# Edge sums of a graph layer in four runs of chunks on the array's column quarters

## The chip, the cores and the metric

The kernel runs on one core of a Trainium2 chip. The metric is the device time of one execution in microseconds (us). Before the change it is 3286.42 us, the median of 3 runs (3284.51 to 3290.54).

## The reference

Two graph convolution layers over 6250 nodes with 256 features and 206250 edges (sorted by destination), then a mixture of 8 experts on every node, two of them weighted. All is fp32.

```python
x = x + gnn(layernorm(x), edge_index, edge_weight1, W1, b1, W2, b2)
x = x + moe(layernorm(x)[None], router_w, w1, b1, w2, b2)[0]

# gnn, self loops included; norm = dinv[row] * ew * dinv[col]
def gcn_layer(h, W, b):
    h = h @ W.T + b
    msg = norm * h[row]
    out = segment_sum(msg, col, num_segments=n)
    return relu(out)

# moe: top 2 of softmax(tokens @ router_w.T), renormalised
for e in range(8):
    h = gelu(tokens @ w1[e] + b1[e])
    out = out + combine[:, e:e + 1] * (h @ w2[e] + b2[e])
```

## The kernel before

**Tiling.** Nodes lie in 49 tiles of 128. Edges lie in chunks of 128, one edge per partition, and 11 chunks make a group (GROUP). As the edges are sorted by destination, the destinations of one group lie within a window of 64 nodes (WINDOW). The first 28 tiles of the first layer and the first 33 of the second are summed from gathered edges, in 85 and 100 groups. The other tiles are dense: the kernel builds their block of the adjacency matrix and multiplies it with all 49 tiles of rows.

**One group** (`edge_groups`, lines 1518 to 1608) passes through these steps:
- `sp_indices` (L1536): SyncE loads the group's source indices.
- `pool_gather` (L1544): GpSimd starts 11 indirect gathers, one per chunk, into one of three slots of `ring`. The first 8 (EARLY) count on `s_row`, the last 3 on `s_last`. It waits until the slot's earlier group has been summed.
- `dve_place` (L1553, L1557): VectorE makes, for each edge, a one-hot row of 64 columns times the edge's weight: 11 x 64 = 704 elements per partition.
- `pe_sum` (L1584): TensorE multiplies the one-hots (as weights) with the gathered rows, even chunks into PSUM partitions 0 to 63 of bank 0, odd ones into 64 to 127. Each is an fp32 matmul, which shows as two weight loads and two matmuls: 22 for a group.
- `act_copy` (L1571): ScalarE copies the sums to `sum_rows`.
- `pe_turn` (L1592): TensorE multiplies `sum_rows` with `fold` (two identities on top of each other), which adds the two halves and turns them: 64 columns per half of the features.
- `dve_add` (L1561, L1566): VectorE loads the window's first node into a register (`value_load` of `base_near`), then adds the turned sums to `agg` at that place.

**Who waits for the add.** In the second layer the turned sums lie in bank 0, beside the sums, so `pe_sum` waits for the add of the group before (L1578), and ScalarE waits for it (`wait_added`, L1597) in each round's second part, ahead of the relu L1185. In the first layer a tile's own rows wait for it (L1806). `pe_turn` waits for the add before it in both.

**The first layer** (`first_layer`) has 7 bodies of 12 slots, one group each. Three dense tiles are built in a body, each over four slots: VectorE makes one-hots (L1727, L1730, L1734), TensorE multiplies them (`pe_build`, L1745), ScalarE copies the result into `adjacency` (L1759), in eight batches over slots 0, 1 and 2; in slot 3 TensorE applies the block (L1774 to L1783), with the turn of its group in the middle, once the tile's own rows are loaded. Most of slots 0 and 1 also carry a row of the second table: VectorE's bias (L1833) stands behind the group's add, then ScalarE's row (L1841) and TensorE's transposes of it (L1850).

**The second layer** (`second_layer`, `round_of`, lines 2088 to 2104) has rounds of two groups and one tile through the experts. TensorE's order in a round: sum of group a, transposed combine weights, hidden 2, bias product (L1274), turn of a, expert 1, hidden 3, expert 2, hidden 4, sum of group b, expert 3 (L1305 at 2609.57 below), turn of b, hidden 5, expert 4, hidden 6, transposes of the relu of the next tile (L1191), expert 5, hidden 7, experts 6 and 7, a third of a dense tile (L2070), and the start of the next tile. VectorE: place, bias sum (L1279), expert 0, **add of a**, experts 1 and 2, place, expert 3, **add of b**, expert 4, residual (L1197) and so on; an expert there is L1313. ScalarE: copy of a, combine copy, GELUs 2 to 4 (L1296), copy of b, GELU 5, wait for the add of b, relu of the next tile (L1185), GELUs 6 and 7.

**Setup** (lines 222 to 347). VectorE finds the first and last destination of each group, GpSimd reduces them over the partitions (L272), VectorE derives windows from them and a choice between this path and a general one. In the next stage GpSimd computes `near`, the column of each edge in its window (L460).

## Time and profile before

| | us |
|---|---|
| median of 3 runs | 3286.42 |
| the profiled execution | 3282.17 |
| its span, first to last instruction | 3280.3 |
| TensorE matmuls busy (88% of the span) | 2882.5 |
| VectorE busy (42%) | 1387.4 |
| ScalarE busy (29%) | 961.1 |
| GpSimd busy (66%) | 2154.5 |
| L1584, the groups' sums, busy in all (4070 passes) | 572.8 |
| L1553 and L1557, place operations, busy in all (185 each) | 163.7, 165.2 |
| L1566, adds, busy in all (185) | 53.0 |

Two more lines of the page are of use. The chain of work that ended last is TensorE for 42% of the span, with L1305 11%, L2070 10%, L1286 8% and L1584 8% ahead. TensorE's granted clock over the span has a mean of 0.937 of the full 2.4 GHz. Busy time of an engine counts instructions that do work. Register, branch and semaphore instructions aren't counted, so an engine can be held up by its own queue while the table shows it idle; the views name that "issue". Matmuls overlap in the array, so the length of one is more than the distance to the next.

### The profile page before, as it was taken

The page shows a single profiled execution, that of the slowest core. Times are in us where ns is not written, and L with a number is a line of the kernel's source. Part 1 is how long each engine was busy: PE and PEld are TensorE (multiplying, and loading weights), DVE is VectorE, ACT ScalarE, POOL GpSimd, SP SyncE. Part 2 cuts the span into 40 slices and gives each one's busy share as a digit, 9 for nine tenths or more (in the row PEclk, how much of TensorE's full clock was granted, in tenths as well). Part 3 has the DMA queues.
Part 4 walks back from the last instruction along what each step waited for, and adds up shares of the span by engine and source line. Part 5 has one row for each costly group of instructions (what it writes and reads, how often), then busy time and mean ns, then how long its engine had stood idle before and what let it go on. Part 6 is the DMA issues. An engine that isn't in the chain of part 4 may idle for free.

```text
span 3280.3 us, 60324 instructions
## 1 busy us (share of the span) xinstructions
PE 2882.5 (88%) x21549; PEld 2465.4 (75%) x21549; DVE 1387.4 (42%) x2988; ACT 961.1 (29%) x2017; POOL 2154.5 (66%) x2085
## 2 busy tenths in 40 slices
PE   5949979799797988979659999999999999999998
PEld 4738867687686877868548887878787878787887
DVE  7243545344443554445314443434344343434343
ACT  2422223222222232222103333333333333333333
POOL 3067777767677776777477766666666666666660
PEclk7779989899898998989879999999999999999999
DMA  4144444534455444544564544444444444444430
GB/s 143 56 132 151 144 140 142 187 125 145 130 171 158 130 142 128 181 146 130 175 213 137 155 123 139 123 137 127 136 129 135 129 132 134 128 137 127 141 113 15
DMA packets 198913, 448.25 MB, mean 137 GB/s; under 512 B 65886, under 2 KB 116710, under 8 KB 196066
## 3 DMA queue, kind: packets, MB, share of 16 engines
q0 software_dynamic: 98736, 269.75, 27.4%
q1 hardware_dynamic: 80482, 158.47, 15.1%
q10 hardware_dynamic: 19536, 17.86, 1.6%
q8 instruction: 107, 1.75, 0.2%
q14 instruction: 52, 0.43, 0.0%
HBM read 357.71 MB, written 88.20 MB: 136 GB/s over the span
## 4 chain that ended last, share of the span: by engine, by line
PE 42%; issue 3%; ACT 3%; POOL 2%; DMA 0%; ACTq 0%; DVE 0%; POOLq 0%; DVEq 0%
PE bank L1305 11%; PE bank L2070 10%; PE bank L1286 8%; PE bank L1584 8%; POOL ring L1544 2%; ACT L1243 1%; PE bank L1592 1%; PE bank L1274 1%; ACT hidden L1296 1%; ACT buf_a L1228 1%; ACT small L1243 1%; PE bank L1220 0%; PE bank L1191 0%; PE bank L1265 0%; PE bank L2063 0%
## 5 line engine op out<-in xcount | busy, mean ns | idle before, releaser
L1544 POOL DMA_INDIRECT ring<-table,idx x2035 | 2096.1, 1030 | 896.6 <-issue 592.9
L1584 PE MATMUL bank<-ring,place 128*64 128x256 f32 x4070 | 572.8, 413 | 91.8 <-DMA ring<-table,idx 79.6
L1584 PEld LDWEIGHTS bank<-ring,place 128*64 128x64 f32 x4070 | 323.7, 148 | 290.1 <-issue 145.8
L1783 PE MATMUL bank<-adjacency_tile,rows 128*128 128x128 f32 x4116 | 477.1, 279 | 0.0
L1783 PEld LDWEIGHTS bank<-adjacency_tile,rows 128*128 128x128 f32 x4116 | 473.1, 195 | 0.0
L1305 PE MATMUL bank<-moe_w_sb,hidden 128*128 128x256 f32 x1568 | 417.1, 391 | 55.8 <-ACT hidden L1296 55.7
L1745 PE MATMUL bank<-weights_by_block,source_low_hot 128*128 128x98 f32 x2688 | 367.1, 295 | 58.1 <-ACT adjacency_tile L1759 57.2
L1286 PE MATMUL bank<-buf_a,moe_w_sb 128*128 128x128 f32 x3136 | 414.7, 278 | 0.0
L1571 ACT ACTIVATE sum_rows<-bank 128x256 f32<-128x256 f32 x185 | 71.1, 384 | 1169.1 <-PE bank L1584 1169.1
L1745 PEld LDWEIGHTS bank<-weights_by_block,source_low_hot 128*128 128x128 f32 x2688 | 349.3, 208 | 83.9 <-ACT adjacency_tile L1759 60.0
L1286 PEld LDWEIGHTS bank<-buf_a,moe_w_sb 128*128 128x128 f32 x3136 | 395.2, 193 | 10.5
L2070 PE MATMUL bank<-adjacency_piece,rows 128*128 128x128 f32 x3136 | 359.6, 276 | 0.0
L2070 PEld LDWEIGHTS bank<-adjacency_piece,rows 128*128 128x128 f32 x3136 | 358.0, 193 | 1.8 <-issue 0.2
L1296 ACT ACTIVATE hidden<-bank,moe_b_sb 128x128 f32<-128x128 f32 x784 | 240.3, 365 | 405.0 <-PE bank L1286 404.4
L1305 PEld LDWEIGHTS bank<-moe_w_sb,hidden 128*128 128x128 f32 x1568 | 267.6, 191 | 119.5 <-issue 94.1
L1313 DVE SCALAR_TENSOR_TENSOR buf_a<-bank,small,buf_a 128x256 f32<-128x256 f32 x392 | 189.1, 482 | 293.1 <-PE bank L1305 280.9
L1759 ACT ACTIVATE adjacency_tile<-bank 128x392 f32<-128x392 f32 x336 | 276.1, 856 | 119.7 <-PE bank L1745 92.0
L1566 DVE TENSOR_TENSOR agg<-agg,bank 128x128 f32 x185 | 53.0, 286 | 539.6 <-PE bank L1592 499.1
L1730 DVE TENSOR_TENSOR source_low_hot<-iota,record_fields 128x1024 f32<-128x1024 f32 x170 | 207.2, 1219 | 0.0
L1727 DVE TENSOR_TENSOR source_high_hot<-iota,record_fields 128x392 f32<-128x392 f32 x170 | 96.0, 565 | 206.1 <-PE bank L1745 204.3
L1557 DVE TENSOR_TENSOR place<-place,w_near 128x704 f32<-128x704 f32 x185 | 165.2, 893 | 20.7
L1553 DVE TENSOR_TENSOR place<-iota,near 128x704 f32<-128x704 f32 x185 | 163.7, 885 | 14.5 <-issue 13.6
(199 smaller groups left out, 1910.5 us busy)
## 6 DMA issues: line engine op xcount, KB each, us to landing
adjacency<-adjacency_tile SPq DMA_DIRECT2D x21, 3136.0 KB
adjacency_piece<-adjacency SPq DMA_DIRECT2D x80, 512.0 KB, 4.0
ring<-table,idx POOLq DMA_INDIRECT x2035
adjacency_piece<-adjacency SPq DMA_DIRECT2D x16, 576.0 KB
rows<-in_x SPq DMA_DIRECT2D x7, 896.0 KB, 12.3
table<-rows SPq DMA_DIRECT2D x7, 896.0 KB, 4.1
buf_a<-table SPq DMA_DIRECT2D x49, 128.0 KB
table<-buf_a ACTq DMA_DIRECT2D x49, 128.0 KB, 1.9
```

The lines of the kernel that those rows point to most:

```text
L1286: last = nc.tensor.matmul(hidden_p[e % 2][:, f * P:(f + 1) * P], store.moe_w1_sb[:, e, k, f * P:(f + 1) * P], y_t[:, k * P:(k + 1) * P], s ...
L1296: nc.scalar.activation(hidden[e % 2][:, k * P:(k + 1) * P], hidden_p[e % 2][:, k * P:(k + 1) * P], ACT.Gelu, bias=moe_b1_sb[:, e * HALF + ...
L1305: last = nc.tensor.matmul(expert_p[e % 2], hidden[e % 2][:, f * P:(f + 1) * P], store.moe_w2_sb[:, e, f, :], start=(f == 0), stop=(f == 1))
L1313: nc.vector.scalar_tensor_tensor(total, expert_p[e % 2], comb[:, e:e + 1], total, ALU.mult, ALU.add).then_inc(s_acc, 1)
L1544: nc.gpsimd.indirect_dma_start(ring[:, g.slot * GROUP + c, :], None, table, bass.IndirectOffsetOnAxis(ap=idx[:, layer, g.lane, c:c + 1], a ...
L1557: nc.vector.tensor_tensor(slot, slot, bc(weights[:, bass.ds(c, GROUP)].unsqueeze(2), [P, GROUP, WINDOW]), ALU.mult).then_inc(s_place, 1)
L1584: last = nc.tensor.matmul(bank[0][half:half + WINDOW, 0:D], store.place[:, g.slot, c], ring[:, g.slot * GROUP + c, :], start=(c < 2), stop ...
L1730: nc.vector.tensor_tensor(low_hot[:, k], bc(iota[:].unsqueeze(1), [P, DENSE_BATCH, P]), bc(fields[:, 0, pairs].unsqueeze(2), [P, DENSE_BAT ...
L1745: last = nc.tensor.matmul(bank[6 + side][:, w * 2 * TILES:(w + 1) * 2 * TILES], low_hot[:, b % 2, q], spread_w[:, b % 2, q].rearrange("p o ...
L1759: nc.scalar.activation(adjacency[:, :, nodes].rearrange("p h n -> p n h"), bank[6 + side][:, 0:DENSE_BATCH * TILES].rearrange("p (n h) -> ...
L1783: last = nc.tensor.matmul(apply_p[:, k * P:(k + 1) * P], rows[:, h, k * P:(k + 1) * P], adjacency[:, h, :], start=False, stop=(h == TILES ...
L2070: last = nc.tensor.matmul(dense_p[:, k * P:(k + 1) * P], rows[:, h, k * P:(k + 1) * P], piece[:, p % 3, h - starts[p], :], start=False, st ...
```

## The change

A group's 11 chunks are split into four runs (SUBS) of 3, 3, 3 and 2 chunks (RUN). Each run gets a window of its own, 32 nodes wide, that begins at the run's first destination, and a column quarter of the array: its sums go to PSUM partitions 0, 32, 64 or 96 on. Chunks are gathered and multiplied in the order 0, 3, 6, 9, 1, 4, 7, 10, 2, 5, 8. The one-hots have 32 columns. The turn becomes two 128 x 128 transposes. The add becomes four, each 32 nodes wide, with a register load each, and each waits for the one before it. Semaphore counts of the add are four times as high. In the setup TensorE spreads the runs' first destinations over the partitions with one product, VectorE computes `near` from them (in place of GpSimd) and checks that every edge lies in its run's window. The general path keeps the window of 64.

```diff
@@ -59,6 +59,10 @@
+RUN = 3
+SUBS = -(-GROUP // RUN)
+SUB_WINDOW = P // SUBS
+ORDER_OF_CHUNKS = [c for k in range(RUN) for c in range(k, GROUP, RUN)]
...
@@ -127,7 +131,7 @@
-        base_near = sb("base_near", [P, GROUPS_2], I32)
+        base_near = sb("base_near", [P, GROUPS_2, SUBS], I32)
...
@@ -244,6 +253,15 @@
+            @block.tensor
+            def _(pe):
+
+                pe.wait_ge(s_dst, 1)
+                pe.wait_ge(s_first, 1)
+                firsts = dst_f[:, 0:FAST_CHUNKS].rearrange("p (g c) -> p g c", c=GROUP)[:, :, 0:GROUP:RUN]
+                nc.tensor.matmul(bank[0][:, 0:GROUPS_2 * SUBS].rearrange("p (g r) -> p g r", r=SUBS), first_row[:],
+                                 firsts, start=True, stop=True).then_inc(s_base, 1)
...
@@ -257,18 +275,21 @@
+                nc.gpsimd.memset(first_row[:], 0.0).then_inc(s_chain_g, 1)
+                pool.wait_ge(s_chain_g, 1)
+                nc.gpsimd.memset(first_row[0:1, :], 1.0).then_inc(s_first, 1)
...
-                pool.wait_ge(s_extent, 4)
+                pool.wait_ge(s_extent, 5)
...
@@ -277,6 +298,7 @@
+                dve.sem_inc(s_dst, 1)
...
@@ -293,6 +315,22 @@
+                dve.wait_ge(s_base, 1)
+                nc.vector.tensor_copy(base_sub[:].rearrange("p g r -> p (g r)"), bank[0][:, 0:GROUPS_2 * SUBS])\
+                    .then_inc(s_near, 1)
+                dve.wait_ge(s_near, 1)
+                by_chunk = near[:].rearrange("p (g c) -> p g c", c=GROUP)
+                dst_by_chunk = dst_f[:, 0:FAST_CHUNKS].rearrange("p (g c) -> p g c", c=GROUP)
+                whole = RUN * (SUBS - 1)
+                nc.vector.tensor_tensor(by_chunk[:, :, 0:whole].rearrange("p g (r c) -> p g r c", c=RUN),
+                                        dst_by_chunk[:, :, 0:whole].rearrange("p g (r c) -> p g r c", c=RUN),
+                                        bc(base_sub[:, :, 0:SUBS - 1].unsqueeze(3), [P, GROUPS_2, SUBS - 1, RUN]),
+                                        ALU.subtract).then_inc(s_near, 1)
+                nc.vector.tensor_tensor(by_chunk[:, :, whole:GROUP], dst_by_chunk[:, :, whole:GROUP],
+                                        bc(base_sub[:, :, SUBS - 1:SUBS], [P, GROUPS_2, GROUP - whole]),
+                                        ALU.subtract).then_inc(s_near, 1)
+                dve.wait_ge(s_near, 3)
+                nc.vector.tensor_reduce(extent_flat[:, REACH:REACH + 1], near[:], AX, ALU.max).then_inc(s_extent, 1)
...
@@ -322,8 +360,9 @@
-                          nc.vector.tensor_scalar(base_c[:], base_f[:, 0:GROUPS_2], float(GATHERED_2 * P), None,
-                                                  ALU.min),
+                          nc.vector.tensor_scalar(base_near[:], base_sub[:], float(GATHERED_2 * P), None, ALU.min),
+                          nc.vector.tensor_scalar(slack[:, GROUPS + 3:GROUPS + 4], extent_all_flat[:, REACH:REACH + 1],
+                                                  -1.0, SUB_WINDOW - 0.5, ALU.mult, ALU.add),
...
@@ -457,9 +495,6 @@
-                    nc.gpsimd.tensor_tensor(near[:].rearrange("p (g c) -> p g c", c=GROUP),
-                                            dst_f[:, 0:FAST_CHUNKS].rearrange("p (g c) -> p g c", c=GROUP),
-                                            bc(base_c[:].unsqueeze(2), [P, GROUPS_2, GROUP]), ALU.subtract)
...
@@ -724,12 +759,12 @@
-            k.place = part("place", [P, GROUPS_PER_STEP, GROUP, WINDOW])
+            k.place = part("place", [P, GROUPS_PER_STEP, GROUP, window])
...
@@ -1528,7 +1563,7 @@
-            turned_p = bank[0][:, D:D + HALF * WINDOW] if layer else bank[1][:, 0:HALF * WINDOW]
+            turned_p = bank[0][:, D:2 * D] if layer else bank[1][:, 0:D]
...
@@ -1540,31 +1575,32 @@
-                for c in range(GROUP):
+                for k, c in enumerate(ORDER_OF_CHUNKS):
...
-                        .then_inc(s_row[g.slot] if c < EARLY else s_last[g.slot], 16)
+                        .then_inc(s_row[g.slot] if k < EARLY else s_last[g.slot], 16)
 
...
-                nc.vector.tensor_tensor(slot, bc(iota[:, 0:WINDOW].unsqueeze(1), [P, GROUP, WINDOW]),
-                                        bc(near[:, bass.ds(c, GROUP)].unsqueeze(2), [P, GROUP, WINDOW]),
+                nc.vector.tensor_tensor(slot, bc(iota[:, 0:SUB_WINDOW].unsqueeze(1), [P, GROUP, SUB_WINDOW]),
+                                        bc(near[:, bass.ds(c, GROUP)].unsqueeze(2), [P, GROUP, SUB_WINDOW]),
                                         ALU.is_equal).then_inc(s_eq, 1)
                 dve.wait_ge(s_eq, g.n + 1)
                 nc.vector.tensor_tensor(slot, slot, bc(weights[:, bass.ds(c, GROUP)].unsqueeze(2),
-                                                       [P, GROUP, WINDOW]), ALU.mult).then_inc(s_place, 1)
+                                                       [P, GROUP, SUB_WINDOW]), ALU.mult).then_inc(s_place, 1)
...
             def dve_add(dve, g):
-                first = dve.value_load(base_near[0:1, bass.ds(g.n, 1)], min_val=0, max_val=GATHERED_2 * P)
-
+                firsts = [dve.value_load(base_near[0:1, bass.ds(g.n, 1), r], min_val=0, max_val=GATHERED_2 * P)
+                          for r in range(SUBS)]
                 dve.wait_ge(s_turned, g.n + 1)
-                wait_for(dve, s_add, g.n)
-                window = store.agg[:, :, bass.ds(first, WINDOW)]
-                nc.vector.tensor_tensor(window, window, turned_p.rearrange("p (k n) -> p k n", k=HALF), ALU.add)\
-                    .then_inc(s_add, 1)
+                by_run = turned_p.rearrange("p (k r n) -> p k r n", k=HALF, r=SUBS)
+                for r in range(SUBS):
+                    wait_for(dve, s_add, g.n * SUBS + r)
+                    window = store.agg[:, :, bass.ds(firsts[r], SUB_WINDOW)]
+                    nc.vector.tensor_tensor(window, window, by_run[:, :, r, :], ALU.add).then_inc(s_add, 1)
...
@@ -1575,26 +1611,27 @@
                 pe.wait_ge(s_row[g.slot], g.turn * (16 * EARLY) + 16 * EARLY)
                 if layer:
-                    wait_for(pe, s_add, g.n)
-                for c in range(GROUP):
-                    if c == EARLY:
+                    wait_for(pe, s_add, g.n * SUBS)
+                for k, c in enumerate(ORDER_OF_CHUNKS):
+                    if k == EARLY:
 
                         pe.wait_ge(s_last[g.slot], g.turn * (16 * (GROUP - EARLY)) + 16 * (GROUP - EARLY))
-                    half = (c % 2) * WINDOW
-                    last = nc.tensor.matmul(bank[0][half:half + WINDOW, 0:D], store.place[:, g.slot, c],
-                                            ring[:, g.slot * GROUP + c, :], start=(c < 2), stop=(c >= GROUP - 2))
+                    r = c // RUN * SUB_WINDOW
+                    last = nc.tensor.matmul(bank[0][r:r + SUB_WINDOW, 0:D], store.place[:, g.slot, c],
+                                            ring[:, g.slot * GROUP + c, :], start=(c % RUN == 0),
+                                            stop=(c % RUN == RUN - 1 or c == GROUP - 1), tile_position=(0, r))
                 last.then_inc(s_sum, 1)
 
             def pe_turn(pe, g):
                 pe.wait_ge(s_copy, g.n + 1)
-                wait_for(pe, s_add, g.n)
+                wait_for(pe, s_add, g.n * SUBS)
                 for k in range(HALF):
-                    last = nc.tensor.matmul(turned_p[:, k * WINDOW:(k + 1) * WINDOW],
-                                            store.sum_rows[:, k * P:(k + 1) * P], fold[:], start=True, stop=True)
+                    last = nc.tensor.transpose(turned_p[:, k * P:(k + 1) * P], store.sum_rows[:, k * P:(k + 1) * P],
+                                               ident[:])
                 last.then_inc(s_turned, 1)
 
             def wait_added(eng, n):
-                eng.wait_ge(s_add, n + 1)
+                eng.wait_ge(s_add, n * SUBS + SUBS)
```

## Rows read from the trace of the kernel before

**Rows 1.** The table of stretches: us, busy us and instructions by engine, granted clock, DMA.
```profile
240.00:1602.00 1362.00, 1190.09 (x9289) 1049.10 (x9291) 624.65 (x892) 338.95 (x514) 1008.57 (x914) 0.91 0.46 148
1722.00:3240.00 1518.00, 1436.32 (x10551) 1219.06 (x10550) 613.45 (x1688) 516.33 (x1267) 982.33 (x1019) 1.00 0.44 129
```

**Rows 2.** TensorE's timeline in the second layer: start us, length us, line, operation, count, idle before.
```profile
2597.17 1.13 PE L1305 MATMUL bank<-moe_w_sb,hidden 128*128 128x256 f32 x4 [1.19 <-ACT hidden L1296]
2598.23 2.80 PE L1584 MATMUL bank<-ring,place 128*64 128x256 f32 x22
...
2606.84 2.80 PE L1584 MATMUL bank<-ring,place 128*64 128x256 f32 x22
2609.57 1.13 PE L1305 MATMUL bank<-moe_w_sb,hidden 128*128 128x256 f32 x4
2610.54 0.56 PE L1592 MATMUL bank<-fold,sum_rows 128*128 128x64 f32 x4
...
2613.64 0.38 PE L1191 MATMUL bank<-ident,buf_a 128*128 128x128 f32 x2
...
2630.35 0.87 PE L1584 MATMUL bank<-ring,place 128*64 128x256 f32 x6
```

**Rows 3.** Waits, 240 to 1602 and 1750 to 3230: total us, times, longest.
```profile
PE bank L1774 <- DMA buf_a<-table: 69.5, 6, 12.2
...
POOL ring L1544 <- PE bank L1584: 205.5, 80, 5.6
```

**Rows 4.** TensorE's timeline cut to 2597.0 to 2598.3, and to 2600.3 to 2601.2.
```profile
2598.23 0.44 PE L1584 MATMUL bank<-ring,place 128*64 128x256 f32 x2
...
2600.01 1.03 PE L1584 MATMUL bank<-ring,place 128*64 128x256 f32 x6
```

**Rows 5.** VectorE's timeline in the second layer, 2603 to 2612.
```profile
2603.51 0.48 DVE L1313 SCALAR_TENSOR_TENSOR buf_a<-bank,small,buf_a 128x256 f32<-128x256 f32 x1 [0.23 <-DVE buf_a L1279]
2604.43 0.29 DVE L1566 TENSOR_TENSOR agg<-agg,bank 128x128 f32 x1 [0.43 <-issue]
...
2606.46 0.88 DVE L1553 TENSOR_TENSOR place<-iota,near 128x704 f32<-128x704 f32 x1
2607.46 0.89 DVE L1557 TENSOR_TENSOR place<-place,w_near 128x704 f32<-128x704 f32 x1
2610.74 0.48 DVE L1313 SCALAR_TENSOR_TENSOR buf_a<-bank,small,buf_a 128x256 f32<-128x256 f32 x1 [2.39 <-PE bank L1305]
2611.64 0.29 DVE L1566 TENSOR_TENSOR agg<-agg,bank 128x128 f32 x1 [0.41 <-issue]
```

**Rows 6.** Line 1561, whole run (ns min/median/max, first and last start), then 1143 to 1148.
```profile
L1561 DVEq FUSED_REGOPS  x347: 46/190/203, 201.8 to 3227.4; - x174
L1561 DVEq TENSOR_LOAD <-base_near x185: 299/305/327, 201.5 to 3227.1; - x185
L1561 DVEq SEQ_ASSERT  x185: 23/23/39, 202.1 to 3227.6; - x185
...
L1561 DVEq FUSED_REGOPS  x2: 53/122/190, 1144.8 to 1145.2; - x2
```

**Rows 7.** ScalarE's timeline, 2598 to 2617.
```profile
2612.60 0.41 ACT L1185 ACTIVATE buf_a<-agg 128x256 f32 x1
```

**Rows 8.** Timelines of VectorE and then TensorE in the first layer, 1139 to 1205.
```profile
1146.66 0.28 DVE L1566 TENSOR_TENSOR agg<-agg,bank 128x128 f32 x1
...
1139.18 2.80 PE L1584 MATMUL bank<-ring,place 128*64 128x256 f32 x22
...
1149.64 2.03 PE L1745 MATMUL bank<-weights_by_block,source_low_hot 128*128 128x98 f32 x16 [0.95 <-ACT adjacency_tile L1759]
...
1161.81 3.74 PE L1745 MATMUL bank<-weights_by_block,source_low_hot 128*128 128x98 f32 x16 [2.35 <-ACT adjacency_tile L1759]
```

**Rows 9.** Timelines of VectorE and SyncE's queue in the setup, 0 to 27.
```profile
24.01 0.15 DVE L347 TENSOR_TENSOR choice_i<-slack_min,span_max 128x1 int32<-128x1 f32 x1
...
4.33 20.80 SPq L235 DMA_DIRECT2D rows<-in_x  x7
```

24 lines of the change are left out of this document (14 added, 10 removed).

## Prediction, made before the changed kernel was timed

> **What bounds the kernel now.** I read the table of stretches first. It splits the run in two long parts: the first layer, in which TensorE's matmuls are busy 1190 of 1362 us at a mean granted clock of 0.91, and the second, 1436 of 1518 us at 1.00 [rows 1]. VectorE is busy for less than half of either. So TensorE's order of work sets the time in both, and every microsecond taken from it counts until another engine is late for it.
>
> TensorE's timeline of one round of the second layer shows that order: a round has two group sums (L1584, 22 instructions each, for an fp32 matmul runs in two passes), at 2598.23 and 2606.84, and TensorE hardly waits between them [rows 2]. The next round's first sum starts at 2630.35, 32.12 us later, and the 47 rounds from 1722 us on repeat it. GpSimd's gathers are not the limit there: it waits 205 us for the sums [rows 3]. In the first layer the same table of waits shows 69.5 us of TensorE waiting for a table row from memory, 6 times some 12 us, always ahead of the dense product in a body's first four slots [rows 3]: what a sum gains just before that wait is lost.
>
> **The sum itself.** The 22 passes have 2.80 - 0.38 = 2.42 us from first start to last: 11 steps of 0.22 us [rows 2]. Cut to its opening, the view has two passes at once; cut to its end, six passes from 2600.01 on, which are two pairs and two singles if they fill the steps at 0.22 us: 2600.01 (2), 2600.23 (2), 2600.44, 2600.66 [rows 4]. So the two column halves already run side by side, one chunk on each, and the eleventh chunk's two passes go one behind the other: 12 steps. With four quarters and the order 0, 3, 6, 9, 1, 4, 7, 10, 2, 5, 8 the chunks form rounds of 4, 4 and 3, each of two steps: 6 steps. Gain 6 x 0.22 = **1.3 us per sum**. The bounds are 0 (nothing more runs side by side) and 1.3. The turn goes from four passes in 0.56 us to two transposes, for which the same shape took 0.38 [rows 2]: 0.18 us more. If nobody were late, 1.48 us x 185 groups = 274 us would go. VectorE's one-hot weights become half as wide, 352 elements; (0.88 - 0.29) / (704 - 128) = 1.02 ns per element by two of its rows [rows 5], so two operations save 0.36 us each. They are done long before their sum, so I count nothing for that.
>
> The Trainium skill ("TensorE: Matmul & The Clock Gate", Part 3) says that matmuls on different column groups start some 4 ns apart and overlap, and that three column tiles measured 2.38 times one. The trace agrees for two: by its pairs, 22 passes take 2.42 us where 21 steps one by one would take 4.6.
>
> **What the change adds: VectorE's add.** One register load and one add per group become four of each. The load of a window's start (L1561) is a memory load of 305 ns, register work of 190, an assertion of 23 and, where the address is computed, 46 ns more [rows 6]. With the gaps between them I take 0.72 us from one to the next: in the second layer an add starts 0.92 us behind the operation ahead of it (2603.51 to 2604.43; 2610.74 to 2611.64), although that ended after 0.48 [rows 5], and 0.2 of the 0.92 are the waits and the address of the add. VectorE's queue takes these in order, so three more cost **2.17 us**, between 1.7 (the durations alone, with no gap and no address) and 2.4.
>
> An add of 64 elements is not in the trace. It lies between nothing and the 0.29 us of 128 elements; by 1.02 ns per element it is 0.22, and I take that, as it comes from the row nearest to it. Each add waits for the one before: from the end of one place operation (2606.46 + 0.88) to its dependent at 2607.46 are 0.12 us [rows 5]. Four adds take 4 x 0.22 + 3 x 0.12 = 1.24 us instead of 0.29, up to 1.5 if the wait is an instruction of its own.
>
> **Second layer, one round.** Times run from the start of the first sum (2598.23). Before: first add of group a at 6.20, second sum at 8.61, e3 (the product at 2609.57) at 11.34, VectorE's operation on e3 at 12.51, add of group b at 13.41, ScalarE's relu at 14.37, TensorE's transposes of it at 15.41 [rows 2, 5, 7].
> - After the change VectorE reaches the operation ahead of a's add at 5.28 - 1.3 = 3.98. The first add starts at 3.98 + 0.92 + 2.17 = 7.07 and the last ends at 8.31. The second sum writes the bank that they read, so it waits for all four: TensorE is there at 8.61 - 1.3 - 0.18 = 7.13 and starts at 8.36. A new wait of 1.2 us.
> - e3 starts at 8.36 + 1.43 = 9.79, VectorE's operation on it at 10.96, b's first add at 10.96 + 0.90 + 2.17 = 14.03, and the last ends at 15.27. ScalarE waits for all four adds of b ahead of its relu and, queued behind it, two GELUs. The relu runs from 15.32 to 15.73, TensorE's transposes start at 15.8. TensorE is ready for them at 9.79 + 4.07 - 0.18 = 13.68, so it waits 2.1 us.
> - 15.8 instead of 15.41: **+0.4 us per round, 47 rounds, +18 us.** The gain of 3.0 us per round is more than eaten by two waits. Behind the transposes the chain is as before.
> - With the load at 0.64 (address shared) a round comes to about -0.1; with the longer waits between adds to +0.8: -5 to +38 us.
>
> **First layer.** Here the loads are partly covered: the sequence for the add at 1146.66 begins at 1144.8, when the one-hots ahead of it are still running [rows 6, 8]. In slots 0 and 1 of four, the bias, ScalarE's row and its copy of the next block stand behind the add, and TensorE's third build waits for that copy (0.95 at 1149.64, 2.35 at 1161.81) [rows 8]. From the start of the sum (1139.18 for slot 0; the one-hots follow TensorE's first build, so they move forward by 1.3): loads from 4.3, first add at 4.3 + 4 x 0.72 + 0.1 = 7.25 instead of 7.48, bias 0.95 - 0.23 = +0.7 late, and the slot as well. In slot 1 the one-hots cannot move forward by all of 1.3, as they follow the place operations: +1.0. TensorE then stands still 3 to 5 us in each; a wait of 2.35 is followed by a build of 3.74 us, where others take 2.03 [rows 8], and I add 1.3 for slot 0 (slot 1 has that already). Slots 2 and 3 keep the full 1.48 each. Per four slots 0.7 + 1.0 + 1.3 - 3.0 = 0; the seven slots before the wait for memory lose their gain, 7 x 1.48 = 10. **Together +12 us**, between -20 (no further fall of the clock) and +55.
>
> **Setup.** Four VectorE operations come in ahead of the reduction over partitions: a copy of 400 elements, subtractions of 900 and 200, a maximum over 1100. 2600 elements x 1.02 ns, and 4 x 0.16 us that an operation takes besides (0.29 less 128 elements [rows 5]), are 3.3 us. Before, VectorE ended at 24.16, and SyncE issued its loads until 25.13 [rows 9], so 1 us hides: +2. GpSimd loses an operation that nobody on the path waits for. TensorE's one product and GpSimd's two fills lie under the load of dst.
>
> **The sum.** The profiled execution took 3282.2 us, 3280.3 of them its span. 3282 + 2 + 12 + 18 = 3314. The median of the three runs, 3286.4, is 4 us above that execution, so I predict **3318 us**.
>
> **Rivals.**
> 1. *The forecast*: the register loads and adds take back all of the gain. Chance 0.55; alone it ranges from 3275 to 3380 by the bounds above (0.38 slower, 0.08 the same, 0.09 faster).
> 2. *The gain arrives* (the side of faster). If VectorE's loads run into each other, no add is late. Breaking even needs 0.65 us per load. At half the price, 0.36, a round loses 2 x 3 x 0.36 = 2.2 us of waits and ends at -1.8, 47 rounds -84, with some 50 in the first layer: 3150; with the loads free, 3286 less 141, less 78 x 1.48 = 115 (all but the seven slots): about 3030. For it: only one load in a row has been seen on this queue. Against it: the 0.92 us above, in which VectorE had nothing else to do. Chance 0.20.
> 3. *The sums don't get shorter.* If matmuls start strictly in program order and a chunk's two passes stand behind each other in it, then the second pass of each chunk holds up the next quarter and there are 12 steps however many quarters. Against it: the sum begins with a pair and ends with two singles [rows 4], which that order wouldn't give. Price 1.3 x (94 + 85) = 233: 3550. Chance 0.08. The Trainium skill (same page and Part) says that matmuls are in strict order of start and end, which is this rule.
> 4. *The clock falls in the second layer too.* It stands at 1.00 there [rows 1], with waits of TensorE no longer than 1.2 us; I foresee 2.1 at one place, and 2.35 was followed by half clock in the first layer. It decides from where my 2.1 comes out as long as that 2.35. A build lost 1.7 us by it [rows 8]; in two rounds of three that is +53: 3370. Chance 0.17.
>
> **How the numbers follow.** 3318 is the likeliest case's. The range of 8 in 10 goes from 3215 (half of rival 2 lies below) to 3420 (rival 3 lies above). Slower 0.38 + 0.08 + 0.17 = 0.63, same 0.08, faster 0.09 + 0.20 = 0.29; 0.2% is about what a measurement can tell.
>
> **What would show it.** L1584's passes should span 1.1 us from first to last start (2.4 if rival 3 holds). L1561 should show 740 memory loads, and the add's first start 3.1 us behind VectorE's operation ahead of it (0.9 to 2 for rival 2). TensorE should wait 1.2 us ahead of every second sum and 2.1 ahead of L1191's transposes in each round, with relu L1185 following the add. The round from sum to sum should be 32.5 instead of 32.1 us. The clock of the second layer tells of rival 4. If the round is under 31.5 us, the price of the loads was wrong.

## The result, and the profile of the changed kernel

The changed kernel takes **3424.67 us** (median of four runs, 3421.09 to 3426.11) where the kernel before takes 3285.55: a ratio of 1.042, with a 95% interval of 1.041 to 1.044. I had predicted 3318 us with a range of 3215 to 3420. The sign was right, the size was not: 139 us were lost where I foresaw 32, and the result lies just above the range. The profiled execution took 3424.3 us, 3422.7 of them its span, 142 more than the span before.

The table of stretches, cut at the changed kernel's own stages; columns as in [rows 1]:

```profile
240.00:1666.00 1426.00, 1127.62 (x9153) 989.48 (x9151) 623.45 (x1141) 341.06 (x518) 986.83 (x917) 0.86 0.45 142
1788.00:3382.00 1594.00, 1344.70 (x10372) 1143.03 (x10371) 597.21 (x1975) 516.28 (x1271) 965.70 (x1018) 0.97 0.42 123
```

TensorE is busy for less than before (1128 against 1190 us, 1345 against 1436), so its work did shrink, and both stretches are longer. It waits more, and the granted clock is lower in both: 0.86 for 0.91, and 0.97 where it was 1.00 all through.

TensorE's timeline of one round of the second layer, which answers to [rows 2]:

```profile
2707.98 1.50 PE L1620 MATMUL bank<-ring,place 128*32 128x256 f32 x22
...
2716.30 1.50 PE L1620 MATMUL bank<-ring,place 128*32 128x256 f32 x22 [1.22 <-DVE agg L1603]
2717.72 1.13 PE L1340 MATMUL bank<-moe_w_sb,hidden 128*128 128x256 f32 x4
2718.69 0.38 PE L1629 MATMUL bank<-ident,sum_rows 128*128 128x128 f32 x2
...
2723.80 0.45 PE L1226 MATMUL bank<-ident,buf_a 128*128 128x128 f32 x2 [2.08 <-ACT buf_a L1220]
2724.08 1.90 PE L1340 MATMUL bank<-moe_w_sb,hidden 128*128 128x256 f32 x4
```

(L1620, L1340, L1629, L1226 are the lines that were L1584, L1305, L1592 and L1191.) The sum is 1.50 - 0.38 = 1.12 us from first pass to last start, where it was 2.42. Both waits that I had foreseen are there, 1.22 and 2.08 us. What I had given a chance of 0.17 is the last row: behind the 2.08 us the four matmuls of L1340 take 1.90 us, where the same four took 1.13 at 2717.72. That is half clock.

VectorE's timeline of the same round, which answers to [rows 5], and the load's line, which answers to [rows 6]:

```profile
2711.95 0.48 DVE L1348 SCALAR_TENSOR_TENSOR buf_a<-bank,small,buf_a 128x256 f32<-128x256 f32 x1 [0.23 <-DVE buf_a L1314]
2714.96 1.29 DVE L1603 TENSOR_TENSOR agg<-agg,bank 128x64 f32 x4 [2.52 <-issue]
...
2718.89 0.48 DVE L1348 SCALAR_TENSOR_TENSOR buf_a<-bank,small,buf_a 128x256 f32<-128x256 f32 x1 [0.53 <-PE bank L1340]
2721.91 1.29 DVE L1603 TENSOR_TENSOR agg<-agg,bank 128x64 f32 x4 [2.53 <-issue]
```

```profile
L1596 DVEq FUSED_REGOPS  x1388: 57/186/203, 207.6 to 3368.5; - x199
L1596 DVEq TENSOR_LOAD <-base_near x740: 285/293/1076, 207.2 to 3368.2; - x185
```

The first add starts 3.01 us behind the operation ahead of it, where I had 0.92 + 2.17 = 3.09, and "issue" names no engine: VectorE's own queue is loading registers. The waits from 240 to 1666 us have the first layer's side of it:

```profile
PE bank L1887 <- ACT buf_a L1878: 108.7, 33, 3.8
...
PE bank L1782 <- ACT adjacency_tile L1796: 85.1, 40, 4.9
...
PE bank L1811 <- DMA buf_a<-table: 72.8, 6, 13.0
```

The first two are the chain behind the late add: bias, ScalarE's row, its copy of the next block. The wait for memory ahead of the dense product is nearly as it was (69.5 us [rows 3]). The slot in which it stands, the last of a body's first four, takes 40.2 us on average in the bodies from the second on, where it took 39.9, while the last slot of the other fours is 1.5 us shorter: there the gain is lost, as foreseen.

**Where the 142 us are**, by the starts of the sums in both traces: 5.1 in the setup (the first sum starts at 198.14 in place of 193.06), 58.8 in the 84 groups of the first layer's seven bodies, 2.6 between the layers, 74.7 in 46 rounds of the second layer (1567.1 us in place of 1492.4), 1.1 behind them. I had 2 for the setup, 12 for the first layer and 18 for the second.

### The profile page after: what moved, and what is told of

Same layout as the page of the kernel before. It is cut to its first block, busy times and chain, and to the rows that moved or that the text cites. A ratio compares the mean times of both kernels' runs of the same rounds, so it can differ in the third digit from the quotient of the medians.

```text
span 3422.7 us, 62970 instructions
## 1 busy us (share of the span) xinstructions
PE 2718.4 (79%) x21181; PEld 2322.1 (68%) x21181; DVE 1371.2 (40%) x3547; ACT 959.4 (28%) x2017; POOL 2108.7 (62%) x2086
## 3 DMA queue, kind: packets, MB, share of 16 engines
q14 instruction: 138, 1.13, 0.1%
## 4 chain that ended last, share of the span: by engine, by line
PE 26%; issue 7%; DVEq 7%; DVE 5%; ACT 4%; POOL 2%; ACTq 0%; DMA 0%; POOLq 0%
PE bank L2107 10%; PE bank L1340 7%; DVEq L1596 6%; PE bank L1620 4%; PE bank L1321 3%; DVE agg L1603 3%; POOL ring L1579 2%; ACT L1278 1%; PE bank L1226 1%; PE bank L1309 1%; DVE buf_a L1314 1%; ACT buf_a L1220 1%; DVEq L1603 1%; ACT buf_a L1263 1%; ACT small L1278 1%
## 5 line engine op out<-in xcount | busy, mean ns | idle before, releaser
L1579 POOL DMA_INDIRECT ring<-table,idx x2035 | 2053.3, 1009 | 1072.2 <-issue 603.2
L1603 DVE TENSOR_TENSOR agg<-agg,bank 128x64 f32 x740 | 164.3, 222 | 841.9 <-PE bank L1629 421.9
L1340 PE MATMUL bank<-moe_w_sb,hidden 128*128 128x256 f32 x1568 | 435.9, 406 | 56.7 <-ACT hidden L1331 56.7
L1782 PE MATMUL bank<-weights_by_block,source_low_hot 128*128 128x98 f32 x2688 | 410.1, 317 | 85.6 <-ACT adjacency_tile L1796 85.1
L1620 PE MATMUL bank<-ring,place 128*32 128x256 f32 x4070 | 337.5, 441 | 174.4 <-DMA ring<-table,idx 90.7
L1782 PEld LDWEIGHTS bank<-weights_by_block,source_low_hot 128*128 128x128 f32 x2688 | 391.5, 230 | 122.0 <-ACT adjacency_tile L1796 88.4
L1321 PE MATMUL bank<-buf_a,moe_w_sb 128*128 128x128 f32 x3136 | 431.9, 286 | 0.0
L1321 PEld LDWEIGHTS bank<-buf_a,moe_w_sb 128*128 128x128 f32 x3136 | 416.8, 202 | 13.5 <-issue 0.3
L1340 PEld LDWEIGHTS bank<-moe_w_sb,hidden 128*128 128x128 f32 x1568 | 283.1, 200 | 121.2 <-issue 72.4
L1620 PEld LDWEIGHTS bank<-ring,place 128*32 128x32 f32 x4070 | 136.8, 122 | 310.7 <-issue 154.8
L1771 DVE TENSOR_TENSOR weights_by_block<-source_high_hot,record_fields 128x784 f32<-128x784 f32 x170 | 164.6, 968 | 0.0
```

The costliest lines, as they stand in the source:

```text
L1321: last = nc.tensor.matmul(hidden_p[e % 2][:, f * P:(f + 1) * P], store.moe_w1_sb[:, e, k, f * P:(f + 1) * P], y_t[:, k * P:(k + 1) * P], s ...
L1340: last = nc.tensor.matmul(expert_p[e % 2], hidden[e % 2][:, f * P:(f + 1) * P], store.moe_w2_sb[:, e, f, :], start=(f == 0), stop=(f == 1))
L1579: nc.gpsimd.indirect_dma_start(ring[:, g.slot * GROUP + c, :], None, table, bass.IndirectOffsetOnAxis(ap=idx[:, layer, g.lane, c:c + 1], a ...
L1603: nc.vector.tensor_tensor(window, window, by_run[:, :, r, :], ALU.add).then_inc(s_add, 1)
L1620: last = nc.tensor.matmul(bank[0][r:r + SUB_WINDOW, 0:D], store.place[:, g.slot, c], ring[:, g.slot * GROUP + c, :], start=(c % RUN == 0), ...
L1782: last = nc.tensor.matmul(bank[6 + side][:, w * 2 * TILES:(w + 1) * 2 * TILES], low_hot[:, b % 2, q], spread_w[:, b % 2, q].rearrange("p o ...
```

## The experiments

Thirteen kernels, in the order in which they ran. "Layer 1" is the time from the first sum to the 85th, "round" the mean of 46 rounds of the second layer, both from each kernel's trace. Before: 1407 us and 32.44 us; changed: 1466 and 34.07.

| kernel | us | ratio to before (95%) | layer 1 | round |
|---|---|---|---|---|
| changed | 3424.7 | 1.042 (1.041 to 1.044) | 1466 | 34.07 |
| one load for four registers | 3120.3 | 0.950 (0.946 to 0.953) | 1394 | 29.36 |
| before, four loads | 3396.4 | 1.034 (1.031 to 1.038) | 1478 | 33.28 |
| changed, wait filled | 3382.4 | 1.030 (1.027 to 1.034) | 1469 | 33.23 |
| changed, one add | 3232.2 | 0.985 (0.981 to 0.989) | 1408 | 31.27 |
| one load, code moved by 42 | 3097.5 | 0.943 (0.940 to 0.945) | 1364 | 29.33 |
| changed, code moved by 42 | 3403.9 | 1.037 (1.034 to 1.039) | 1449 | 34.07 |
| before, code moved by 86 | 3278.6 | 0.999 (0.997 to 1.000) | 1404 | 32.44 |
| changed, loads early | 3244.1 | 0.987 (0.984 to 0.990) | 1420 | 31.33 |
| changed, loads unchecked | 3474.9 | 1.057 (1.054 to 1.060) | 1478 | 34.96 |
| before, load unchecked | 3286.8 | 1.001 (0.999 to 1.002) | 1402 | 32.44 |
| one load, early, moved by 42 | 3100.7 | 0.944 (0.943 to 0.946) | 1374 | 29.33 |
| one load, moved by 13 | 3114.4 | 0.949 (0.948 to 0.951) | 1381 | 29.34 |
| before, code moved by 214 | 3303.6 | 1.006 (1.005 to 1.008) | 1410 | 32.44 |

**1. One load for the four registers.** The four bases of a group lie side by side, and one load can fill four registers. The edit also drops the range assertions behind the loads.

```diff
-                firsts = [dve.value_load(base_near[0:1, bass.ds(g.n, 1), r], min_val=0, max_val=GATHERED_2 * P)
-                          for r in range(SUBS)]
+                _, firsts = nc.values_load_multi_w_load_instructions(
+                    base_near[0:1, bass.ds(g.n, 1), :], engines=[dve.engine], min_val=0, max_val=GATHERED_2 * P,
+                    skip_runtime_bounds_check_because="the bases are clamped to this range when they are formed")
```

> The changed kernel, but the four base nodes of a group come into four registers by one load (four elements from one row), without the range assertions behind it, in place of four loads with one each. In the changed kernel VectorE's queue spends 2.87 us per group from the first load to the wait behind the last (2711.84 to 2714.65); here some 0.4 us (one load 0.29, its address 0.06). Theory (the loads in VectorE's queue are what turned the gain into a loss): the wait of 1.22 us before the second sum and the one of 2.08 us before the transposes of the relu go, and the half clock behind them; a round of the second layer falls from 33.4 to 34 us to 29 to 30.5 us, TensorE's granted clock there returns to 1.00, and the whole comes to 3150 to 3220 us. Rival (the four chained adds, or sums in column quarters as such, are what costs): the adds stay at 1.24 us, so a wait of 1 us or more stays before the transposes, and the whole stays at 3300 us or more.

Measured: 3120.3 us, 5% below the kernel before and 30 us below the theory's range. VectorE's timeline of it, in a round of the second layer:

```profile
2423.01 0.48 DVE L1348 SCALAR_TENSOR_TENSOR buf_a<-bank,small,buf_a 128x256 f32<-128x256 f32 x1 [0.23 <-DVE buf_a L1314]
2423.69 1.29 DVE L1604 TENSOR_TENSOR agg<-agg,bank 128x64 f32 x4 [0.19 <-issue]
```

and TensorE's:

```profile
2426.07 1.50 PE L1621 MATMUL bank<-ring,place 128*32 128x256 f32 x22
...
2431.33 0.38 PE L1226 MATMUL bank<-ident,buf_a 128*128 128x128 f32 x2
2431.55 1.03 PE L1340 MATMUL bank<-moe_w_sb,hidden 128*128 128x256 f32 x4
```

The add comes 0.68 us behind the operation ahead of it, not 3.01, and neither the second sum nor L1226 has a wait. The clock of the second layer is 1.00 again, and a round is 29.36 us: 3.08 less than before, where two sums and two turns promise 2 x (1.3 + 0.18) = 2.96. The gain had been there all the time, behind the loads. Against the changed kernel a round is 4.71 us shorter, where VectorE's queue is 2.33 us shorter for each of its two groups. That this comes out one for one is partly chance: some 0.9 us of the 4.71 are the clock's (run 3) and 0.15 come from the fetching of VectorE's code (run 8).

**2. The kernel before with four loads** shows the loads' price without the narrow sums.

```diff
                 first = dve.value_load(base_near[0:1, bass.ds(g.n, 1)], min_val=0, max_val=GATHERED_2 * P)
+                for _ in range(3):
+                    dve.value_load(base_near[0:1, bass.ds(g.n, 1)], min_val=0, max_val=GATHERED_2 * P)
```

> The kernel before with its 64-column sums and its one add, but with three further loads (assertion included) of the same base behind the first, their values unused: 2.17 us more in VectorE's queue per group. Theory (the loads are the cost): in the second layer the add of the second group of a round comes out late by some 2.2 us, where the kernel before had next to nothing to spare, so a round lengthens by 1.5 to 2.5 us and the half clock appears behind that wait; with the first slots of a body in the first layer the whole comes to 3380 to 3450 us. Rival (extra loads hide in VectorE's idle time, since it is busy for well under half of the span): 3285 to 3300 us.

Measured: 3396.4 us, in the range, but otherwise made up than expected. Of 110 us only 0.84 per round, 39 us, are in the second layer, and no half clock at all; 70 are in the first. TensorE waits 0.6 us ahead of the transposes in place of 2.08, and not at all ahead of the second sum. With a sum of 2.42 us its work covers more of the loads, and this kernel also has one add for a group where the changed kernel has four in a row. Run 4 separates the two: with four loads, one add and the narrow sums the wait is 1.2 us. So the wait of 2.08 us, and the clock that follows it, needs all three: the loads, the chained adds, and sums short enough for TensorE to arrive early.

**3. The wait filled.** Only the clock is tried here.

```diff
+                if store.fill:
+                    wait_for(pe, s_x1, t.k)
+                    for k in range(store.fill):
+                        nc.tensor.transpose(rows_p[:, 0:P], ident[:], ident[:])
                 pe.wait_ge(s_relu, t.k + 1)
```

> The changed kernel with eight transposes of the identity (0.22 us each, 1.8 us; their output is overwritten) in TensorE's queue just ahead of its wait for the relu in each round of the second layer, into a bank region that is free there. They do nothing but fill the idle 2.08 us. Theory (the idle wait drops TensorE's clock, at 1.2 us per round on average): the granted clock of the second layer rises from 0.97 to 1.00, the rounds even out at 32.6 us, and the whole falls by 47 x 1.2 = 56 us to about 3370 us. Rival (the clock falls for another cause, such as the heat of the longer work or the column quarters): the half clock stays, and the whole is 3420 to 3445 us.

Measured: 3382.4 us, 42 less than the changed kernel. The second layer's row of the table of stretches, then a round of TensorE's timeline:

```profile
1788.00:3340.00 1552.00, 1343.94 (x10736) 1143.21 (x10735) 593.84 (x1962) 513.81 (x1265) 967.78 (x1019) 1.00 0.43 127
```

```profile
2732.76 1.04 PE L1227 MATMUL bank<-ident 128*128 128x128 f32 x8
2735.04 0.44 PE L1230 MATMUL bank<-ident,buf_a 128*128 128x128 f32 x2 [1.24 <-ACT buf_a L1220]
2735.31 1.04 PE L1344 MATMUL bank<-moe_w_sb,hidden 128*128 128x256 f32 x4
```

The eight transposes took 1.04 us, not 1.8, which left an idle 1.24; even so the clock stays at 1.00 and L1344 takes 1.04 in place of 1.90. The second layer is 38.7 us shorter though TensorE has more to do. In the changed kernel half clock shows in 26 of 46 rounds; they average 34.84 us and the others 33.07, and 26 x 1.77 = 46 us. That is a little too much, for the rounds are of three kinds, three to a turn of the loop, and half clock is rarer in one of them; compared within its kind a round loses 1.5 to 1.7 us, 42 in all. So the clock is about half of the 75 us lost there. I had priced it at 53 in rival 4. The rounds did not even out at 32.6: they are 32.6, 34.1 and 33.0 in turn, before 32.1, 33.1 and 32.1. Some 0.45 us of the second kind's is taken up below, under run 8; why the third kind has 0.9 more than before and the first 0.5 I haven't traced.

**4. One add for four.**

```diff
-                for r in range(SUBS):
-                    wait_for(dve, s_add, g.n * SUBS + r)
-                    window = store.agg[:, :, bass.ds(firsts[r], SUB_WINDOW)]
-                    nc.vector.tensor_tensor(window, window, by_run[:, :, r, :], ALU.add).then_inc(s_add, 1)
+                wait_for(dve, s_add, g.n * SUBS)
+                window = store.agg[:, :, bass.ds(firsts[0], P)]
+                nc.vector.tensor_tensor(window, window, turned_p.rearrange("p (k n) -> p k n", k=HALF), ALU.add)\
+                    .then_inc(s_add, SUBS)
```

> The changed kernel with its four loads, but with one add of the whole 128 columns per half at the base of the first run, in place of four chained adds of 32 (so the sums of the later runs land at the wrong nodes). The four adds take 1.24 us from the start of the first to the end of the last; the one should take 0.30 to 0.45 us, so 0.8 to 0.9 us go from the path per group. If waits shorten one for one: the waits of 1.22 and 2.08 us in a round become 0.35 and 1.2 us, a round of the second layer falls from 33.4 to 34 to about 31 us, the half clock mostly goes, and the whole comes to 3250 to 3310 us. If only the loads matter: 3400 us or more.

The kernel leaves out the other three runs' bases, so most of its sums land at wrong nodes; it is of use for its time only. Measured: 3232.2 us, below the range, with four loads still in the queue:

```profile
2421.48 0.42 DVE L1601 TENSOR_TENSOR agg<-agg,bank 128x256 f32 x1 [2.55 <-issue]
```

The one add takes 0.42 us, 0.87 less than the four with their waits. The waits of 1.22 and 2.08 us become 0.36 and 1.22, half clock doesn't show in the second layer, and a round is 2.80 us shorter: 2 x 0.87 of queue, some 0.9 of clock and 0.15 of the fetching of code (run 8). So the loads aren't special. What counts is how much stands in VectorE's queue ahead of the last add's end, and past some point the clock goes with it.

**5, 6. The loop's place in TensorE's code.** In the one-load kernel one thing in the first layer was still much worse than before: the first slot of a body took 18.2 us (median of seven) in place of 13.7. Its sum is cut in two. TensorE's timeline of the one-load kernel:

```profile
996.63 1.04 PE L1621 MATMUL bank<-ring,place 128*32 128x256 f32 x11 [1.81 <-issue]
999.62 1.85 PE L1621 MATMUL bank<-ring,place 128*32 128x256 f32 x11 [1.95 <-issue]
```

Eleven passes, an idle time that no engine ended, eleven more at half clock. Ahead of it TensorE's queue has its branch back to the loop's start. Of the changed kernel (L1992), in ns:

```profile
L1992 PEldq COMPARE_BRANCH  x6: 83/3622/3947, 603.9 to 1662.1; - x6
```

The branch takes 3.6 us in each of five turns and 0.08 in the last, which falls through (before: median 3.58). I took the stop within the sum for the fetch of the next piece of code, and moved the code.

```diff
+                    for _ in range(84):
+                        pe.wait_ge(s_pair_w, 1)
                     pe_fields(pe, 0, 0, 0)
```

(Two such waits make one instruction: 42.)

> The one-load kernel, whose only difference is that 42 instructions (waits that are long satisfied) stand once in TensorE's program ahead of the first layer. They move all later code of TensorE by 42 instructions. In the trace of the one-load kernel TensorE's queue spends 3.5 to 3.9 us in the branch back to the loop's start (it waits there for code), then runs 11 of the 22 passes of the loop's first sum and stands still for 2.1 to 3.2 us more. The code arrives in packets of 8192 bytes, 128 instructions; by the compiled program the loop starts 29 instructions ahead of such a border in the changed and the one-load kernel, and 115 ahead of it in the kernel before. Theory (the second stop is for the next packet of code, and comes from where the loop starts): with 42 more instructions the loop starts 115 ahead of a border, the stop within the sum is gone, the first slot of a body falls from 18.2 to some 14.5 us, and the whole by 6 x 3.5, some 20 us, to 3095 to 3110 us. Rival (the stop belongs to the column quarters or to data): 3120 us or a little more, the stop where it was.

> The changed kernel (four loads) with the same 42 instructions ahead of the first layer in TensorE's program. Theory of the code's position: the first slot of a body falls from 19.1 us by 2 to 4 us in six bodies, the whole from 3425 to 3400 to 3413 us; what is left of the first layer's loss (some 40 of 59 us) is that of the loads and adds. Rival: no change within 5 us.

Measured: 3097.5 us and 3403.9 us, both as expected. The stop is gone in both; of the moved one-load kernel:

```profile
978.40 1.50 PE L1621 MATMUL bank<-ring,place 128*32 128x256 f32 x22 [1.85 <-issue]
```

The first slot falls to 14.0 us, and in the changed kernel from 19.1 to 15.1. So about 20 us of the changed kernel's time came from nothing that the change says: its code is a different length, and the loop began at another place.

**7. The same in the kernel before**, with 172 waits, 86 instructions.

> The kernel before, with 86 such instructions ahead of the first layer, so that its loop starts 30 instructions ahead of a packet's border, as in the changed kernel. Theory of the code's position: TensorE now stands still in or just behind the loop's first sum here too, for 1.5 to 3 us; its passes at 0.11 us each hide 0.6 us more of it than the changed kernel's at 0.05. The first slot of a body grows from 13.7 to 15.5 to 17.5 us, and the whole by 10 to 22 us to 3295 to 3308 us. Rival (it comes with the column quarters): 3281 to 3290 us.

Measured: 3278.6 us, ratio 0.999, no stop. A miss, kept open until runs 12 and 13.

**8. The loads early.**

```diff
+            def dve_bases(dve, g):
+                parts.firsts = [dve.value_load(base_near[0:1, bass.ds(g.n, 1), r], min_val=0, max_val=GATHERED_2 * P)
+                                for r in range(SUBS)]
...
+                    e.dve_bases(dve, g)
                     e.dve_place(dve, group_of(i, SLOTS, s + 1))
```

> The changed kernel with all four loads per group and their assertions, but issued ahead of the operand build of the next group (and so ahead of the waits that stand between it and the add) in place of right ahead of the add. Theory (it is the place of the loads in VectorE's queue, not their number, that costs): for the first group of a round of the second layer they then lie in the idle 2.4 us ahead of the bias, and the wait of 1.22 us before the second sum goes; for the second group they stand ahead of 1.2 us of work that isn't urgent, so of the 2.08 us before the transposes some 1 us stays. A round falls from 34.2 to 31.5 to 33 us, the first layer by up to 30 us, the whole to 3310 to 3390 us. Rival (four loads cost the same wherever they are, since VectorE's queue runs in order): 3415 us or more.

Measured: 3244.1 us, 181 less than the changed kernel and 1.3% below the kernel before, with not one instruction fewer. That is far below the expected 3310 to 3390: the place of the loads was worth more than I gave it. Two rounds of three take some 29.7 us, where one load has 29.0. The third takes 34.0 to 35.4: it is the one behind VectorE's own branch, and there VectorE and then TensorE show

```profile
2431.61 0.52 DVE L1588 TENSOR_TENSOR place<-iota,near 128x352 f32<-128x352 f32 x1 [6.49 <-issue]
```

```profile
2433.88 1.78 PE L1340 MATMUL bank<-moe_w_sb,hidden 128*128 128x256 f32 x4 [3.37 <-DVE buf_a L1348]
```

Of the 6.49 us the loads are 2.9, and 3.44 lie between VectorE's branch (2424.89) and the loop's first instruction (2428.33). **VectorE fetches the code of its loop anew.** Each page of the profile counts the packets of code by queue; this queue's counts follow the length of VectorE's code. Of the kernel before, the changed and the one-load kernel:

```profile
q14 instruction: 52, 0.43, 0.0%
```

```profile
q14 instruction: 138, 1.13, 0.1%
```

```profile
q14 instruction: 59, 0.48, 0.0%
```

By the transfers' times the changed kernel fetched 57 of them between 1850 and 3000 us, five on each turn of the loop, the kernel before and the one-load kernel none. By the compiled programs, VectorE's loop of the second layer has 236 instructions before, 278 with one load, 308 with one add, 344 in the changed kernel, 368 with the loads unchecked; the last two fetch (57 and 56 packets), the others at most 2. The first layer shows the same: there VectorE's loop has 343 instructions in the kernel before, and five packets come on each turn; in the kernel before with its load unchecked (run 10) it has 319, and none comes. So what is kept ends somewhere between 319 and 343 in these kernels. No run moved VectorE's code, so its length and its place aren't told apart. In the changed kernel VectorE's addition of the experts' bias (L1314) behind that branch starts 3.74 us behind the round's first sum where it is 3.33 in the other two rounds, and the second sum follows 0.45 us later than in those. That is some 7 us over 15 turns, and no part of my sum.

**9. The loads without their assertions.**

```diff
-                firsts = [dve.value_load(base_near[0:1, bass.ds(g.n, 1), r], min_val=0, max_val=GATHERED_2 * P)
+                firsts = [dve.value_load(base_near[0:1, bass.ds(g.n, 1), r])
```

> The changed kernel with its four loads at their place, but without the range assertion of each (in the trace a load is an address computation of 0.06 us, the load of 0.29, a computation of 0.19 and an assertion of 0.02, with 0.035 between them; the last two go). VectorE's queue then spends some 4 x 0.42 = 1.7 us per group in place of 2.87, while one load without assertions took 3120 us and four with them 3425. Theory (the time goes one for one with what stands in VectorE's queue ahead of the add, until the wait is used up): 1.2 us less per group, near half of the way between the two, so 3240 to 3300 us, with TensorE's clock of the second layer back at 1.00. Rival (each load costs the same whatever its assertion, or a threshold decides): 3400 us or more, or 3150 us or less.

Measured: 3474.9 us, **50 us slower**, where I expected 125 to 185 faster. VectorE's timeline says why:

```profile
2401.94 0.48 DVE L1348 SCALAR_TENSOR_TENSOR buf_a<-bank,small,buf_a 128x256 f32<-128x256 f32 x1 [0.54 <-PE bank L1340]
2404.17 0.22 DVE L1603 TENSOR_TENSOR agg<-agg,bank 128x64 f32 x1 [1.75 <-issue]
2404.87 0.22 DVE L1603 TENSOR_TENSOR agg<-agg,bank 128x64 f32 x1 [0.48 <-DVE agg L1603]
2405.56 0.22 DVE L1603 TENSOR_TENSOR agg<-agg,bank 128x64 f32 x1 [0.47 <-DVE agg L1603]
```

A load whose range isn't stated is still checked, at each use: two assertions ahead of every add, 1480 in all, between the adds, which run 0.70 us apart in place of 0.36. From the first load to the end of the last add the queue takes 4.52 us, in the changed kernel 4.27, with one load 1.94. So my edit had made the queue longer, and the time went the same way. It did not go one for one: 0.25 us x 185 groups is 46 us, but by the table 12 of the 50 are in the first layer and 41 in 46 rounds of the second, 0.89 for a round with 0.5 more of queue. There the wait ahead of the transposes grew from 2.1 to 2.3 us, and the time at half clock from 89 to 130 us.

**10. Control: the kernel before with its load unchecked**, taken as in run 1.

> Control: the kernel before with its one load taken the same way as in the one-load kernel, without the assertion (0.25 us less per group in VectorE's queue). Both theories: 3262 to 3285 us, so that nearly all of what the one-load kernel gains over the kernel before comes from the shorter sums. If it came to 3200 us or less, the one-load kernel's gain would be that of the dropped assertion.

Measured: 3286.8 us, ratio 1.001: a little above what I expected. So the 5% by which run 1 beats the kernel before is not the dropped assertion's. How much of its 304 us against the changed kernel comes from three loads fewer and how much from four assertions fewer, no run separates, for run 9 put the assertions elsewhere.

**11. One load, early, code moved.**

> The one-load kernel with its loop of the first layer moved by 42 instructions (3097 us), and with the one load issued ahead of the next group's operand build. With four loads that place brought 181 us (3425 to 3244). Theory: the one load of 0.4 us is hidden for the most part already, and in the second layer TensorE waits nowhere for the add any more, so only some 0 to 15 us are left in it, mostly in the first slots of the first layer: 3080 to 3100 us. Rival (a round has still room, since GpSimd's gathers take about 28 us of its 29.3): 3060 us or less.

Measured: 3100.7 us, at the upper end of what I expected, against 3097.5 with the load at its place; a round is 29.33 us in both. Once no wait of TensorE ends with an add, an earlier load brings nothing.

**12. The one-load kernel moved by 13.**

> The one-load kernel with 13 instructions ahead of the first layer in TensorE's program in place of 42, so that by the compiled program its loop starts 16 instructions ahead of a border of 128 instructions in place of 29. Theory of the border: the stop that lay behind pass 11 of the loop's first sum now lies behind pass 4 or 5 (6.5 passes of two instructions earlier), and it is as long or longer, since less is hidden: 3115 to 3130 us. Rival (the position matters in another way than by this border): the stop is gone or stays behind pass 11.

Measured: 3114.4 us, just under the range, and the stop is behind pass 5 in all five turns:

```profile
983.29 0.63 PE L1621 MATMUL bank<-ring,place 128*32 128x256 f32 x5 [1.77 <-issue]
986.08 2.13 PE L1621 MATMUL bank<-ring,place 128*32 128x256 f32 x17 [2.17 <-issue]
```

So the stop is at a fixed place of the code, and the loop's start moves against it.

**13. The kernel before moved by 214.** What was open was the miss of run 7. A further 80 waits stand behind the first layer, which keep the second layer's loop at its old place against the borders.

> The kernel before, with 214 instructions ahead of the first layer (and 41 behind it, which put the second layer's loop 254 ahead of a border, as it was), so that by the compiled program the first layer's loop starts 29 instructions ahead of a multiple of 256. With the changed kernel the stop within the loop's first sum lay behind 11 passes for a start 29 instructions ahead of a multiple of 128 and behind 5 for 16 ahead, but the kernel before, moved to 29 ahead of such a multiple, had no stop. These three agree if only every second multiple counts: code comes in pairs of 8192-byte packets, and 29 and 16 ahead were ahead of a multiple of 256 too, while the kernel before was then 157 ahead of one. By the Trainium skill's page 'Runtime: NRT & Kernel Launch', section 'Instruction fetch mechanics', code is refilled in blocks of 256 instructions. Theory of the border at 256: TensorE stops behind pass 11 or 12 of the first sum of the loop, for 1.2 to 2.2 us (the resumption comes some 2.6 to 3.3 us behind the sum's start, as in the changed kernel), the sum then spans 3.7 to 4.7 us in place of 2.42, the first slot of a body grows by 1.3 to 4 us, and the whole comes to 3292 to 3315 us. Rival (the stop needs the narrow sums): no stop, 3278 to 3295 us.

Measured: 3303.6 us, ratio 1.006 (1.005 to 1.008). The stop is there, with the wide sums of the kernel before, behind pass 11 in all five turns:

```profile
1008.43 1.50 PE L1584 MATMUL bank<-ring,place 128*64 128x256 f32 x11 [2.41 <-issue]
1011.19 1.51 PE L1584 MATMUL bank<-ring,place 128*64 128x256 f32 x11 [1.26 <-issue]
```

That is as expected, but the 20 us are not a measure of the stop: the first sum starts at 205.7 in place of 193.1. The first slots of bodies two to seven are 12.7 us longer together, and the first body, which begins later, is 13.9 shorter. The stop and its place fit a border at multiples of 256 instructions; one at every 128, as I had first taken it, doesn't fit run 7. The stop has nothing to do with column quarters. Another line of the profile's page fits this. The 8 KB packets of 128 instructions that I had gone by (`q14` above) are VectorE's. Those of queue `q8`, which come at TensorE's branches, are of 16 KB, at the same size of an instruction 256 of them; of the changed kernel:

```profile
q8 instruction: 106, 1.74, 0.2%
```

By the transfers' times one of them starts at 1028.22 us, within TensorE's branch (1027.22 to 1031.11), and the next at 1032.29; the sum that began at 1031.38 stops behind its eleventh pass and goes on at 1034.56. In run 5 the sum starts at 978.40 and the packet at 978.86, but there the border lies 243 instructions on, and nothing stops. The Trainium skill ("Runtime: NRT & Kernel Launch", Instruction fetch mechanics) gives blocks of 256 instructions and warns that a taken branch can force a fetch; TensorE's traces agree, with 3.6 us at the branch and 1.1 to 3.5 us at the next border.

## Why the prediction missed, step by step

- **The sum** (6 steps in place of 12): right. 1.12 us where I foresaw 1.1, and the passes start in fours, within 0.02 us of each other and 0.22 us from four to four, with two threes at the end. Rival 3, the strict order by which nothing would get shorter, fell.
- **The loads and adds**: right. 3.01 us where I had 3.09; an add of 64 elements takes 0.22 us and the four 1.29 with the waits between them.
- **The second layer's two waits**: right, 1.22 and 2.08 us where I had 1.2 and 2.1. Rounds in which the clock stays up average 33.07 us, and 33.23 with the wait filled: 0.6 to 0.8 over before, where I had 0.4. The fetch of VectorE's code is 0.15 of the rest; the other 0.1 to 0.2 I haven't traced.
- **The step that failed, second layer: the clock.** I wrote that it decides "from where my 2.1 comes out as long as that 2.35", priced it at +53 us, gave it 0.17 and left it out of the sum. It fell in 26 of 46 rounds, 42 us by the rounds and 39 by run 3. The mechanism was on my list, at a price somewhat too high; what failed is the rule behind the chance. The length of the wait did not decide: half clock followed 22 of 30 waits of 2.07 to 2.12 us, and only 4 of 15 waits of 2.43 to 2.46 us, the third kind of round. Which of the waits it follows stays open. A forecast whose own sum makes a new TensorE wait about as long as one that is already followed by half clock in the same trace should take the fall as the likely case. With it the sum would have been 3371.
- **The term that was mis-sized: the first layer**, +12 us (its own terms add up to 11) with an upper bound of 55, measured 58.8. For the second and third four slots of a body the balance of nothing was nearly right: they are 4.3 us longer each over seven bodies. In the third, slot 0 went from 12.4 to 15.1 us and slot 1 from 13.9 to 15.0, where I had +2.0 and +1.0. The first four lost 50.2 us where I had 10. Some 17 us are the loop's place in the code (run 6), which was nowhere in my working. Another part is slot 2, which I let keep its 1.48 us: in the first four it carries a row of the second table too, and TensorE waits 14.2 us for ScalarE there, where it waited for nothing. The clock is in these figures: 440 us at half clock from the first sum to the 85th where before there were 248. With one load that stretch is 13 us shorter than before even with the loop in its bad place (26 in run 12; the profiled execution of run 1 was 10 us slower than its median), and 44 shorter out of it. So but for the loop's place the loss hung on VectorE's queue.
- **The setup**: +2, measured 5.1. The four operations took what I had summed: VectorE's last one ended at 24.16 [rows 9] and now at 27.48. What I missed follows it:

```profile
27.33 0.15 DVE L385 TENSOR_TENSOR choice_i<-slack_min,span_max 128x1 int32<-128x1 f32 x1
29.05 3.80 DVE L528 TENSOR_SCALAR base_high_i<-base_i 128x148 int32<-128x148 int32 x1 [1.58 <-issue]
28.95 3.82 POOL L498 MEMSET counts_padded<- 128x4464 f16 x1
```

That operation took 0.24 us before and now 3.80, while GpSimd fills a tile at the same time (the last line), since its own first operation there is gone. I had costed that removal at nothing. That the two collide is a reading of the trace and wasn't tried.
- **Rival 2, the gain arrives**: its mechanism ("if VectorE's loads run into each other") did not happen, they are strictly one behind the other. But its price was near for a kernel that avoids them: 3030 for loads at no cost, and 3097 measured with one load and the code moved.
- **In sum**, 110 us lie between my 32 and the 142 in the spans: 57 in the second layer (39 to 42 of the clock, 7 of the fetching of VectorE's code, the rest untraced), 47 in the first, 3 in the setup, and 4 between and behind the layers, for which I had nothing.

## What to carry to other kernels

Before a change that shortens work on the bounding engine, write down what stands in the other engines' queues ahead of the hand-over, in instructions and not in busy time: VectorE is busy for some 40% of this kernel, and 2.3 us more of register loads and assertions in its queue, group by group, turned a gain of 5% into a loss of 4%. Then try the same work in one instruction, or ahead of a wait that is there anyway; both made this change pay, 0.950 and 0.987 of the time before, and with the loop moved off the code border it is 0.943. And when a new wait of TensorE comes out near the length of one that is already followed by half clock, count the clock in.
